# First attention: the next batch's rows scaled a tile per pair in one buffer, its context loaded at the batch head, and two operations reordered

**Profiler page.** How to read it: one execution, slowest core, us unless ns; L and a number is a source line. 1 busy time by engine, 2 the same in 40 slices (tenths; PEclk the granted TensorE clock), 3 DMA queues, 4 the chain that set the end, 5 groups by cost and what they waited for, 6 DMA issues and landing times. The chain is left out here.

```text
span 3295.6 us, 40332 instructions
## 1 busy us (share of the span) xinstructions
PE 3098.3 (94%) x14204; PEld 1886.0 (57%) x14204; DVE 2310.2 (70%) x3680; ACT 1630.6 (49%) x1850; POOL 1303.7 (40%) x610
## 2 busy tenths in 40 slices
PE   6999999999999999999999969799999999999578
PEld 4556556556556566565565546455555555554368
DVE  5675785675775766757746524688888888888589
ACT  3443443443443434534534412366676576666388
POOL 1764774764765756747746723200000000000102
PEclk9999999999999999999999979799999999999798
DMA  8454553453553453544535332322322323222202
GB/s 219 112 124 110 128 139 89 114 146 85 126 147 83 106 144 99 123 123 107 125 102 121 78 106 80 83 44 65 73 50 66 67 49 72 66 49 59 72 13 90
DMA packets 182475, 317.40 MB, mean 96 GB/s; under 512 B 35081, under 2 KB 94289, under 8 KB 182289
## 3 DMA queue, kind: packets, MB, share of 16 engines
q1 hardware_dynamic: 182288, 315.00, 38.9%
HBM read 92.58 MB, written 29.36 MB: 37 GB/s over the span
## 5 line engine op out<-in xcount | busy, mean ns | idle before, releaser
L900 POOL TENSOR_TENSOR a_prob_sum<-a_prob_sum,a_prob 128x1024 f32<-128x1024 f32 x384 | 924.3, 2407 | 60.5 <-ACT a_prob L620 5.7
L620 ACT ACTIVATE a_prob<-a_t 128x1024 f32<-128x1024 f32 x512 | 516.6, 1025 | 660.5 <-PE a_t L445 472.7
L767 DVE TENSOR_REDUCE a_mhalves<-a_m 128x1 f32<-128x512 f32 x1024 | 690.2, 680 | 115.0 <-PE a_m L409 107.7
L1650 ACT ACTIVATE a_prob<-a_t 128x1024 f32<-128x1024 f32 x512 | 497.2, 1024 | 183.7 <-PE a_t L1491 182.8
L1747 DVE TENSOR_REDUCE a_mhalves<-a_m 128x1 f32<-128x512 f32 x807 | 537.5, 685 | 59.5 <-PE a_m L1470 55.2
L452 PE MATMUL a_o<-a_prob,a_v_all 128*64 128x512 f32 x2048 | 494.2, 605 | 0.0
L409 PE MATMUL a_m<-a_kh_n,a_qz 128*128 128x512 f32 x1024 | 415.0, 417 | 19.3 <-DVE a_kl_n L761 15.0
L900 POOL TENSOR_TENSOR a_prob_sum<-a_prob 128x1024 f32<-128x1024 f32 x64 | 153.3, 2395 | 575.0 <-ACT a_prob L620 511.8
L1470 PE MATMUL a_m<-a_vh,a_qz 128*128 128x512 f32 x807 | 335.7, 436 | 10.5 <-DVE x_sb L1819 4.5
L437 PE MATMUL a_t<-a_q_hl,a_k_hh 128*128 128x512 f32 x1024 | 324.1, 398 | 4.6 <-ACT a_prob L620 4.5
L445 PE MATMUL a_t<-a_q_hm,a_k_lm 66*128 66x512 f32 x1024 | 321.7, 395 | 0.0
(11 more groups left out here) (273 smaller groups left out, 4200.2 us busy)
## 6 DMA issues: line engine op xcount, KB each, us to landing
a_k_hh<-a_kh_n SPq DMA_DIRECT2D x256, 256.0 KB, 4.5
a_k_lm<-a_kl_n SPq DMA_DIRECT2D x128, 256.0 KB, 4.9
a_q_hl<-a_qz SPq DMA_DIRECT2D x128, 128.0 KB, 2.3
a_q_hm<-a_qz SPq DMA_DIRECT2D x128, 128.0 KB, 2.4
a_q_hl<-a_ql_n SPq DMA_DIRECT2D x128, 128.0 KB, 2.4
a_vs<-a_vh SPq DMA_DIRECT2D x256, 64.0 KB, 2.4
a_wq<-wq_parts SPq DMA_DIRECT2D x63, 256.0 KB, 2.7
a_wk<-wk_parts SPq DMA_DIRECT2D x63, 256.0 KB, 3.0
```

Source lines behind the costliest of these rows:

```text
L620: nc.scalar.activation(prob[:, t % RING], ps_t[t % 2][:, :, :], ACT.Exp, scale=SCALE0).then_inc(s_exp, 1)
L767: nc.vector.tensor_reduce(mhalves[:, qt, hd, n:n + 1], ps_m[:, n, :], AX.X, ALU.max).then_inc(s_max, 1)
L900: nc.gpsimd.tensor_tensor(acc, prob[:, (t - 1) % RING] if t == 1 else acc, prob[:, t % RING], ALU.add).then_inc(s_acc, 1)
L1650: nc.scalar.activation(prob[:, t % RB, 2 * j:2 * j + 2, :], ps_t[j][:, :, :], ACT.Exp, scale=SCALE1).then_inc(s_exp, 1)
```

**Starting point.**

| what | value |
|---|---|
| median of three runs | 3297.62 us |
| profiled execution: its own time, span | 3297.44 us, 3295.6 us |
| busy PE, DVE, ACT, POOL | 94%, 70%, 49%, 40% |
| from one `a_mcol` reduction (L775) to the next, in the middle of a batch | 24.5 us |
| the same across the row scaling and the context split, seven batch boundaries | 26.7, 25.8, 29.4, 25.9, 26.6, 25.8, 26.3 us |
| the same across the turning of the rows, seven boundaries | 27.6, 28.3, 27.7, 28.1, 27.7, 28.3, 27.8 us |
| idle time of VectorE behind `a_mcol` in the middle of a batch (waits for `a_qz`, L636) | 4.6 us |
| SyncE at one batch head: end of the context part stores, start of the next weight load | 728.3 us, 733.6 us |
| SyncE issuing one context load (three transfers) | 2.1 us |

**Reference program.**

```python
def _layernorm(x, axis=-1, eps=1e-05):
    m = jnp.mean(x, axis=axis, keepdims=True)
    v = jnp.var(x, axis=axis, keepdims=True)
    return (x - m) / jnp.sqrt(v + eps)

def _L0_xattn_ref(query, context, w_q, w_kv, w_out, b_out):
    q = query @ w_q
    k, v = jnp.split(context @ w_kv, 2, axis=-1)
    ...                      # 16 heads of 64
    scores = jnp.einsum('bhqd,bhkd->bhqk', q, k) * SCALE
    attn = jax.nn.softmax(scores, axis=-1)
    out = jnp.einsum('bhqk,bhkd->bhqd', attn, v)
    return out.transpose(0, 2, 1, 3).reshape(B, NQ, INNER) @ w_out + b_out

x = x + _L0_xattn_ref(_layernorm(x), ctx_768, ...)   # then three more layers
x = x + _L0_ffn_ref(_layernorm(x), ...)
x = x + _L1_xattn_ref(_layernorm(x), ctx_768, ...)
x = x + _L1_ffn_ref(_layernorm(x), ...)
```

**Change tried.** The rows of the next batch are loaded straight into `xn`, once the rows in it have been turned, and scaled there in place, one tile of four after each of four pairs. The context of the next batch is loaded at the batch head, right behind the stores of the current context's parts. VectorE takes the low part of the turned rows between the two low parts of the context. At a batch's last pair TensorE computes the first scores ahead of the first maximum.

```diff
 
 
         ctx_raw = sb("ctx_raw", [P, 2, NK])
-        x_in = ctx_raw[:, 1, :].rearrange("p (t f) -> p t f", f=D)
         ctx_high = sb("ctx_high", [P, NK], F32R)
         ctx_low = sb("ctx_low", [P, NK], F32R)
         ctx_tail = sb("ctx_tail", [P, NK], F32R)
@@ -286,14 +285,16 @@
             def batch(b, first, last):
                 if not last:
 
-                    sp.wait_ge(s_cl, 2 * (b + 1))
-                    sp.dma_start(x_in[:], x_view[:, bass.ds((b + 1) * QT, QT), :]).then_inc(s_xin, 16)
+                    sp.wait_ge(s_tr, b + 1)
+                    sp.dma_start(xn[:], x_view[:, bass.ds((b + 1) * QT, QT), :]).then_inc(s_xin, 16)
 
                 sp.wait_ge(s_cl, 2 * (b + 1))
                 for c, part in enumerate((ctx_high, ctx_low, ctx_tail)):
                     sp.dma_start(ctx_parts[bass.ds(b, 1), :, c, :].rearrange("a p k -> p (a k)"),
                                  part[:].bitcast(F32)).then_inc(s_cs, 16)
 
+                if not last:
+                    load_context(b + 1)
                 stack(pair(b, 1), pair(b, 2))
                 if not first:
                     store(b - 1)
@@ -303,10 +304,6 @@
                 for p in range(2, NP - 2):
                     stack(pair(b, p), pair(b, p + 1))
                 stack(pair(b, NP - 2), pair(b, NP - 1))
-                if not last:
-
-                    sp.wait_ge(s_ln, 14 * (b + 2))
-                    load_context(b + 1)
                 stack(pair(b, NP - 1), None if last else pair(b + 1, 0))
                 if not last:
                     stack(pair(b + 1, 0), pair(b + 1, 1))
@@ -488,6 +485,12 @@
                     scores(pr, 1)
                     if pr.g:
                         pe.wait_ge(s_x, QT * (pr.g // NP))
+                    maxima(2)
+                elif pr.p == NP - 1:
+
+                    scores(pr, 0)
+                    maxima(1)
+                    scores(pr, 1, among())
                     maxima(2)
                 else:
                     maxima(1)
@@ -733,7 +736,7 @@
 
         @block.vector
         def _(dve):
-            rows = [x_in[:, qt, :] for qt in range(QT)]
+            rows = [xn[:, qt, :] for qt in range(QT)]
             first_rows = [x_res[:, qt, :] for qt in range(QT)]
 
             def split_context_low(b, c):
@@ -798,14 +801,18 @@
                         invert(before, qt)
                 if split is not None:
                     split_context_low(split, 0)
+                    split_turned_low(split)
                     split_context_low(split, 1)
-                    split_turned_low(split)
                 if measured is not None:
 
                     dve.wait_ge(s_xin, 16 * measured)
                     row_statistics(nc, dve, rows, stats, mv, veps[:], s_ln, 14 * measured)
                 if scaled is not None:
-                    scale_rows(nc, dve, rows, mv, rstd, xn, s_rstd, scaled + 1, s_ln)
+
+                    b, qt = scaled
+                    dve.wait_ge(s_rstd, b + 1)
+                    nc.vector.tensor_scalar(xn[:, qt, :], xn[:, qt, :], mv[:, qt, 0:1], rstd[:, qt:qt + 1],
+                                            ALU.subtract, ALU.mult).then_inc(s_ln, 1)
                 if nn is not None:
                     split_low(nn)
 
@@ -817,8 +824,8 @@
             def batch(b, last):
                 attend(None, pair(b, 1), pair(b, 2), measured=None if last else b + 1)
                 for p in range(NP - 4):
-                    attend(pair(b, p), pair(b, p + 2), pair(b, p + 3))
-                attend(pair(b, NP - 4), pair(b, NP - 2), pair(b, NP - 1), scaled=None if last else b + 1)
+                    attend(pair(b, p), pair(b, p + 2), pair(b, p + 3), scaled=None if last else (b + 1, p))
+                attend(pair(b, NP - 4), pair(b, NP - 2), pair(b, NP - 1))
                 if last:
                     attend(pair(b, NP - 3), pair(b, NP - 1), None)
                     attend(pair(b, NP - 2), None, None)
```

**Outcome.** Faster: a run takes 0.53% less time than it did.

The changed kernel takes 3282.57 us (median of six runs, 3279.64 to 3285.53) beside 3297.63 us before. The ratio is 0.9947, 95% interval 0.9937 to 0.9958: faster by about 0.5%. The profiled execution took 3282.52 us with a span of 3280.7 us, 14.9 us less than before, and the granted clock is the same (0.973 beside 0.974).

A forecast was written before the change was run, and what follows sets the result against it. TensorE was taken to set the pace in the first attention, one pair of heads every 24.5 us. About 13 us gained before the context split, the turning step even: 3297.6 - 13 = 3284 us, range 3275 to 3292.

The forecast's parts named there:

- the turning step: Step with the turned rows, about 28 us: counted as even, plus or minus 0.5 us a boundary.
- the late context: Scaling-to-context-split step: context load issued only after the scaling, so ScalarE waits at four boundaries, 4.0 us in total.
- block of four scalings: Scaling-to-context-split step: 7.43 us block too long for VectorE's 4.6 us free gap, costing 1.0 to 1.3 us per boundary.
- first scores ahead of the first maximum: Turning step: scores fill TensorE's 1.35 us idle time, yet VectorE, back to back through eight maxima, gains only 0.3 us.
- low part of the turned rows ahead of the context tail: Turning step: TensorE's 0.8 us before the query projection comes back as a wait of about 0.5 us for the tail.
- The strongest way to the other side: Late tail holds the key projection back 2.5 us at seven boundaries: 17 us lost against 13 gained, 3302 us; slower 0.03.
- The 2.1 us of context issue at the batch head: Batch head: extra issue falls between the stores and the next weight load, where SyncE has 5 us to spare.

**Why the forecast was right, and which of its terms were off.**

**The main cause.** The largest part of the gain comes from spreading the four row scalings. They had stood in one block, too long for VectorE's free gap (its idle time of 4.6 us behind the `a_mcol` reduction, which happens once per pair), because GpSimd's additions stretched them to 7.4 us; the block alone put back costs 7.5 us in the steps. By steps, the one between the scaling of the next batch's rows and the split of its context went from 186.4 us over seven batch boundaries to 172.9 us, 13.4 us less; the turning step behind it, in which those rows are transposed and projected, went from 195.5 to 193.1 us. The prediction put 13 us on the first and nothing on the second, and 3284 us stand against 3282.57 us measured. By causes the agreement is partly luck, because two misses cancel: the late context was worth less than was counted, and the new order in the turning step more.

| undone in the changed kernel | cost in the steps, seven boundaries | cost in the median time |
|---|---|---|
| block of four scalings | 7.5 us | 9.8 us |
| late context load, beside the block | 4.8 us lost, 3.5 us given back | 0.1 us |
| first scores ahead of the first maximum | 4.0 us | 5.4 us |
| low part of the turned rows ahead of the context tail | 1.1 us | 1.8 us |

With block and late context both back, but the new order and the separate buffers kept, the kernel took 3292.52 us, 5.9 us less than the kernel before in the same set of runs (3298.38 us). The order accounts for most of that; what the separate buffers do by themselves wasn't tried. The parts in the table add up to 13.9 us of the 15.8 us that the two steps lost, so about 2 us have no cause of their own here.

**The scaling block.** The prediction put the block of four scalings at 1.0 to 1.3 us per boundary, because 7.4 us don't fit VectorE's free gap of 4.6 us. With the block alone put back, each boundary took 25.8 us instead of 24.7, 1.07 us each, 7.5 us in all, and the kernel took 3292.41 us. With the same block but GpSimd's additions of that pair cut to 8 columns per head, the four scalings took 1.39 us, the boundary was back at 24.7 us, and the kernel took 3283.37 us. So the block cost what it did because GpSimd's additions stretched it beyond the gap; in the gap, a single scaling takes 1.09 us and leaves the step at 24.7 us. The prediction assumed about 1.9 us for one, which was too much and changed nothing.

The Trainium skill, "SBUF — State Buffer", section "SBUF: two separate sides", says that GpSimd shares a pair of SBUF ports with some VectorE operations, those in a two-port mode or with two SBUF inputs, and that the later of the two waits for the other's whole instruction. The scaling's durations fit this: 0.40 us beside small additions, 1.07 to 2.63 us beside full ones of 2.4 us, so never longer by more than one addition.

**The late context.** The prediction counted nearly every microsecond of excess at the boundaries as gain. In the step itself that held: with block and late context load both back, the seven steps summed to 185.2 us, 4.8 us above the block alone. But the kernel took 3292.52 us beside 3292.41 us, since the turning steps behind them were 3.5 us shorter (189.6 us beside 193.1), and TensorE's wait for the context tail in them 3.4 us shorter. The kernel before shows the same: at the four boundaries where ScalarE had waited for the context, the context's first low part took 1.22 to 1.31 us and the turning step 27.6 to 27.8 us; at the other three it took 1.69 to 1.84 us and the step 28.1 to 28.3 us. The prediction had no term for this giving back. Nor did the load have to move to the batch head: with the load alone back at its old place in the queue, the boundaries stayed at 24.7 us and no wait returned. It had been late only because it waited for the scaling.

**The turning step.** The prediction had it "even, plus or minus 0.5 us a boundary". Measured were 2.4 us of gain over seven, 0.34 us each: inside that margin, but only because four of the seven boundaries had been short before, with their context late. At the other three the gain is 0.6 to 0.7 us. One part, the low part of the turned rows ahead of the context tail (the low part of the context's last 64 features), came nearly as forecast. It moved TensorE's wait from the query projection (0.80 us) to the key projection; undoing it alone cost 0.15 us per boundary. The new wait was 1.05 us where about 0.5 was forecast, because the forecast counted it from the old start of the key projection, which still had the 0.80 us in front.

The other part, the first scores ahead of the first maximum, was the mis-sized term. The prediction gave it 0.3 us, VectorE's visible wait, on the ground that VectorE's eight reductions behind stood back to back and bound the step. Undoing it alone cost 0.57 us per boundary, 4.0 us in all, with 3287.95 us measured. The reductions stood back to back in the trace, but 0.70 us apart, at the pace of TensorE's matmuls; the ninth starts 0.43 us behind TensorE's ninth maximum in either order. With four score matmuls done earlier (about 0.93 us) TensorE gets through sooner, until it waits for VectorE's reductions. That the filled stretch of 1.35 us wouldn't be worth its length was right.

**The strongest way to the other side**, a tail so late that the key projection loses 2.5 us per boundary, didn't come: it lost 1.05 us of waiting, which replaced another wait. The 2.1 us of context issue at the batch head cost nothing visible (batch head steps 401.1 us before, 401.0 us after).

**What to carry to other kernels.**

Measure work that is to be hidden in a gap with the neighbours it will have there: four scalings of 0.40 us became 7.4 us beside GpSimd and overran a gap of 4.6 us, while one at a time they fit. When a load is late, look at what its queue waits for before moving it. Compare whole steps from one fixed instruction to the next, not single waits: most of what the late context cost in one step was given back in the one behind it. And undo the parts of a change one by one even when the total agrees: here two wrong terms cancelled.

**What the runs showed of the hardware.**

Some VectorE operations have no duration of their own while GpSimd adds: the same scaling took 0.40 us beside small additions, 1.09 us at the median when it stood alone between full additions, and 1.98 us at the median in a block of four. The context tail took 1.22 us at the kernel's start, where GpSimd is not adding, and 2.48 to 3.28 us at the boundaries; the context's first low part took 1.21 to 1.87 us there. Operations that read PSUM stayed at 1.22 to 1.23 us (`a_xnT_low`, `a_kl_n`) in every kernel.

Operands in SBUF are not enough for it. In the changed kernel the row statistics, which read and write SBUF, kept their 0.41 us each while GpSimd added, and the `a_mcol` reduction took 0.17 us at all 64 pairs:

```profile
317.90 1.40 DVE L67 BATCH_NORM_STATS2 a_stats<-a_xn 128x6 f32<-128x256 f32 x4
```

```profile
307.43 14.95 POOL L907 TENSOR_TENSOR a_prob_sum<-a_prob_sum,a_prob 128x1024 f32<-128x1024 f32 x6
```

The records of the stretched operations are counted as busy, so the stretch doesn't show as a wait.
